# Two transformer layers with mixtures of experts: layer 0's low weight halves on VectorE alone, and layer 1's gathers two experts ahead

### What is the reference?

```python
# layer 0: every expert takes its 400 best tokens (n = 1600 tokens, h = 512, ff = 2048)
S = jax.nn.sigmoid(xt @ Wg).T
G, I = jax.lax.top_k(S, k)
ex = xt[I]
hid = jax.nn.gelu(jnp.einsum('ekh,ehf->ekf', ex, W1) + b1[:, None, :], approximate=False)
out = (jnp.einsum('ekf,efh->ekh', hid, W2) + b2[:, None, :]) * G[..., None]
new_x = jnp.zeros_like(xt).at[I.reshape(-1)].add(out.reshape(-1, h))

# layer 1: every token goes to its best expert, up to 200 slots each (ff = 512), as gathers and scatters
h = jax.nn.relu(jnp.einsum('ecd,edf->ecf', expert_in, W1) + b1[:, None, :])
eo = jnp.einsum('ecf,efd->ecd', h, W2) + b2[:, None, :]
```

### What does the change do?

In layer 0, GpSimd's subtraction for w2 is removed and VectorE makes it right behind the one for w1; GpSimd keeps only the gathers and scatters. In layer 1, rows_from and xg grow from two buffers to four, two gathers stand at the start of GpSimd's program, and the gather of expert e + 2 is issued in expert e; the turn of the next expert comes after the first product of the second tile, and its split at the same place. GpSimd still makes layer 1's w2 low halves. In both layers the hardware loop is written out, expert by expert.

```diff
 # layer 1: ffn_stage
+    XR = 4
+    TURN_AT = 1
-        rows_from = st.sb("rows_from", [NQ, 2, NS], U32)
+        rows_from = st.sb("rows_from", [NQ, XR, NS], U32)
-        xg = st.sb("xg", [NQ, 2, NS, TABLE_W], F32)
+        xg = st.sb("xg", [NQ, XR, NS, TABLE_W], F32)
-        def experts(eng, program):
-
-            with eng.Fori(0, E // 2 - 1) as i:
-                for ep in range(2):
-                    program(i * 2 + ep, ep, i, False)
-            for ep in range(2):
-                program(E - 2 + ep, ep, E // 2 - 1, True)
+        def experts(program):
+
+            for e in range(E):
+                program(e, e % 2, e // 2, e >= E - 2)
...
-                gather(0, 0)
+                gather(0)
+                gather(1)
                 w2_low(0, 0)
 
                 def program(e, ep, i, last):
                     for q in range(NQD):
-                        if q == 0 and ahead(ep, last):
-                            gather(e + 1, 1 - ep)
+                        if q == 0 and e + 2 < E:
+                            gather(e + 2)
...
-                        if q == NQD // 2 and ahead(ep, last):
-                            x_high(e + 1, 1 - ep)
+                            if q == NQD // 2 and f == TURN_AT and ahead(ep, last):
+                                x_high(e + 1, 1 - ep)
...
-                        if q == NQD // 2 and ahead(ep, last):
-                            x_low(e + 1, 1 - ep)
+                            if q == NQD // 2 and f == TURN_AT and ahead(ep, last):
+                                x_low(e + 1, 1 - ep)
...
                                 for c in range(DC)]).then_inc(h_done, 1)
+                            if q == NQD // 2 and f == TURN_AT and ahead(ep, last):
+                                turn(e + 1)
                             if before is not None:
                                 second(*before)
                             before = (q, f)
-                        if q == NQD // 2 and ahead(ep, last):
-                            turn(e + 1, 1 - ep, i + 1 + ep)
                     second(*before)
...
 # layer 0: ffn_stage_turned (its loop is written out in the same way)
-                def w2_low(n, par):
-                    for c in range(FQ):
-                        pool.wait_ge(w2_hi_d, n * FQ + c + 1)
-                        nc.gpsimd.tensor_tensor(w2_lo[:, par, c], w2_raw[:, par, c], f32(w2_hi[:, par, c]),
-                                                ALU.subtract).then_inc(w2_lo_d, 1)
...
                 gather(0, 0)
-                w2_low(0, 0)
 
                 def program(e, ep, i, last):
-                    for q in range(NQD):
-                        if q < NQD - 1 or ahead(ep, last):
-                            w2_low(e * NQD + q + 1, (ep * NQD + q + 1) % 2)
-                        if q == 0 and before(i, ep):
-                            wait_first(pool, scattered, (e - 1) * (16 * NS), passed)
-                            scatter(e - 1, 1 - ep)
-                        if q == 0 and ahead(ep, last):
-                            gather(e + 1, 1 - ep)
+                    if before(i, ep):
+                        wait_first(pool, scattered, (e - 1) * (16 * NS), passed)
+                        scatter(e - 1, 1 - ep)
+                    if ahead(ep, last):
+                        gather(e + 1, 1 - ep)
...
-                def w1_low(n, par, c):
+                def w_low(n, par, c):
                     dve.wait_ge(w1_hi_d, n * FQ + c + 1)
                     nc.vector.tensor_tensor(w1_lo[:, par, c], w1_raw[:, par, c], f32(w1_hi[:, par, c]),
                                             ALU.subtract).then_inc(w1_lo_d, 1)
+                    dve.wait_ge(w2_hi_d, n * FQ + c + 1)
+                    nc.vector.tensor_tensor(w2_lo[:, par, c], w2_raw[:, par, c], f32(w2_hi[:, par, c]),
+                                            ALU.subtract).then_inc(w2_lo_d, 1)
...
                             if q < NQD - 1 or ahead(ep, last):
-                                w1_low(e * NQD + q + 1, (ep * NQD + q + 1) % 2, f)
+                                w_low(e * NQD + q + 1, (ep * NQD + q + 1) % 2, f)
```

More of the change, by code:

```diff
@@ L1350, in ffn_stage @@
         rows_to_set = st.sem("rows_to_set")
-        rows_set, gathered = st.sem("rows_set"), [st.sem(f"gathered{i}") for i in range(2)]
+        rows_set, gathered = st.sem("rows_set"), [st.sem(f"gathered{i}") for i in range(XR)]
         x_turned, x_hi, x_lo = st.sem("x_turned"), st.sem("x_hi"), st.sem("x_lo")
@@ L1398, in program, with gather @@
                                          ).then_inc(b2_in[ep], 16)
-                experts(sp, program)
+                experts(program)
             @block.gpsimd
             def _(pool):
-                def gather(e, par):
+                def gather(e):
+                    par = e % XR
                     nc.gpsimd.tensor_copy(rows_from[:, par], slot_rows[:, bass.ds(e * NS, NS)]).then_inc(rows_set, 1)
@@ L1437, in program @@
                             in_=y_val[:, s], in_offset=None, compute_op=ALU.add).then_inc(scattered, 16)
-                experts(pool, program)
+                experts(program)
                 wait_first(pool, scattered, E * (16 * NS), passed)
@@ L1473, in program @@
                                 w_high((u + 1) % 2, i * NQD + (u + 1) // 2 + 1, f)
-                        if q == NQD // 2 and ahead(ep, last):
-                            x_high(e + 1, 1 - ep)
-                experts(act, program)
+                            if q == NQD // 2 and f == TURN_AT and ahead(ep, last):
+                                x_high(e + 1, 1 - ep)
+                experts(program)
             @block.vector
@@ L1515, in program, with turn @@
                         dve.wait_ge(y_biased, e * NS + s + 1)
-                        gate = xg[:, ep, s, bass.ds(e + D, 1)]
+                        gate = xg[:, e % XR, s, bass.ds(e + D, 1)]
                         nc.vector.tensor_scalar(y_val[:, s], y_val[:, s], gate, None, ALU.mult).then_inc(y_ready, 1)
-                experts(dve, program)
+                experts(program)
             @block.tensor
             def _(pe):
-                def turn(e, par, gathers):
-                    pe.wait_ge(gathered[par], gathers * (16 * NS))
+                def turn(e):
+                    par = e % XR
+                    pe.wait_ge(gathered[par], (e // XR + 1) * (16 * NS))
                     for s in range(NS):
@@ L1532, in turn @@
                         last.then_inc(x_turned, 1)
-                turn(0, 0, 1)
+                turn(0)
                 def program(e, ep, i, last):
@@ L1568, in program @@
                             before = (q, f)
-                        if q == NQD // 2 and ahead(ep, last):
-                            turn(e + 1, 1 - ep, i + 1 + ep)
                     second(*before)
-                experts(pe, program)
+                experts(program)
 def ffn_stage_turned(nc, tag, ident, table, acc, slot_rows, w1, b1_cols, w2, b2_cols, slots, act_func):
@@ L1632, in before @@
         def before(i, ep):
-            return not isinstance(i, int) or i * 2 + ep > 0
+            return i * 2 + ep > 0
         with nc.Block() as block:
@@ L1774, in _ @@
                 for c in range(FQ):
-                    w1_low(0, 0, c)
+                    w_low(0, 0, c)
                 x_low(0, 0)
@@ L1812, in turn @@
                         pe.wait_ge(x_lo, e * NS + max(s - 1, 0))
-                        if s < 2 and (not isinstance(e, int) or e > 1):
+                        if s < 2 and e > 1:
                             pe.wait_ge(y_ready, (e - 1) * NS - 1 + s)
```

### What does the profiler show before the change?

One profiled execution on the slowest core, in us unless ns is written; L12 is line 12 of the kernel. 1 busy time (PEld: TensorE's weight loads), 2 busy tenths in 40 slices (PEclk: granted clock), 3 DMA queues, 4 the chain that ended last, 5 costly groups with the idle time before them and its releaser, 6 DMA issues. The chain is left out here.

```text
span 4286.6 us, 60489 instructions
## 1 busy us (share of the span) xinstructions
PE 3723.5 (87%) x22074; PEld 3420.5 (80%) x22074; DVE 2509.1 (59%) x4887; ACT 1996.8 (47%) x3942; POOL 418.8 (10%) x341
## 2 busy tenths in 40 slices
PE   5799999987999999764699899569999999997557
PEld 4799999986999999643699899559999999996345
DVE  4477767763666666536433333246777777775555
ACT  2355555543555555311344444225666656653133
POOL 0000000000000000020234333200000000000225
PEclk9899999987999999786799999879999999996768
DMA  3644444424334333132344433343233233220344
GB/s 112 206 132 140 159 148 137 136 68 139 108 107 131 113 109 109 49 95 73 116 129 122 125 114 114 76 147 95 66 98 95 66 98 95 66 70 19 105 148 120
DMA packets 272635, 466.90 MB, mean 109 GB/s; under 512 B 49220, under 2 KB 181444, under 8 KB 260076
## 3 DMA queue, kind: packets, MB, share of 16 engines
q1 hardware_dynamic: 259308, 443.43, 33.5%
q0 software_dynamic: 13056, 19.86, 2.3%
HBM read 290.35 MB, written 101.76 MB: 91 GB/s over the span
## 5 line engine op out<-in xcount | busy, mean ns | idle before, releaser
L734 ACT ACTIVATE a_work<-a_sc,a_neg_max 100x722 f32<-100x722 f32 x497 | 429.1, 863 | 659.5 <-DVE a_neg_max L814 659.5
L68 PE MATMUL a_up<-a_wv_hi,a_c_lo 128*121 128x512 f32 x1152 | 475.8, 413 | 78.1 <-DVE a_wv_lo L774 78.1
L68 PE MATMUL a_up<-a_c_hi,a_wk_lo 128*128 128x362 f32 (+1 forms) x1536 | 523.1, 341 | 0.0
L68 PE MATMUL a_up<-a_c_lo,a_wk_hi 128*128 128x362 f32 (+1 forms) x1536 | 504.3, 328 | 0.0
L68 PE MATMUL a_up<-a_c_hi,a_wk_hi 128*128 128x362 f32 (+1 forms) x1536 | 503.4, 328 | 0.0
L814 DVE TENSOR_REDUCE a_neg_max<-a_sc 100x1 f32<-100x722 f32 x497 | 449.4, 904 | 47.8 <-PE a_sc L659 47.3
L68 PE MATMUL a_up<-a_wv_lo,a_c_hi 128*121 128x512 f32 x1152 | 456.3, 396 | 0.0
L68 PE MATMUL a_up<-a_wv_hi,a_c_hi 128*121 128x512 f32 x1152 | 455.7, 396 | 0.0
L821 DVE TENSOR_TENSOR a_pt<-a_tp,a_pt 121x600 fp32r<-121x600 f32 x512 | 397.9, 777 | 91.0 <-ACT a_pt L740 82.2
L718 ACT ACTIVATE a_kx<-a_up,a_bk 128x362 fp32r<-128x362 f32 (+1 forms) x768 | 387.4, 561 | 127.4 <-PE a_up L68 127.1
L667 PE MATMUL a_tp<-ident,a_work 100*121 100x100 f32 x3072 | 420.1, 274 | 15.4 <-DVE a_work L806 15.4
(11 more groups left out here) (279 smaller groups left out, 7522.0 us busy)
## 6 DMA issues: line engine op xcount, KB each, us to landing
f_w_raw<-in_L_w SPq DMA_DIRECT2D x80, 1024.0 KB
a_c_hi<-ctx_parts SPq DMA_DIRECT2D x32, 1452.0 KB, 6.9
a_c_lo<-ctx_parts SPq DMA_DIRECT2D x32, 1452.0 KB, 11.4
a_q_in<-queries SPq DMA_DIRECT2D x512, 50.0 KB, 2.2
a_c_raw<-in_ctx_t SPq DMA_DIRECT2D x16, 1452.0 KB, 6.6
ctx_parts<-a_c_hi SPq DMA_DIRECT2D x16, 1452.0 KB, 4.9
ctx_parts<-a_c_lo SPq DMA_DIRECT2D x16, 1452.0 KB, 8.8
a_kx<-a_k_low SPq DMA_DIRECT2D x256, 90.5 KB, 2.2
```

The lines of the kernel that those rows point to most:

```text
L68: last = nc.tensor.matmul(out, w, m, start=(first and n == 0), stop=(final and n == len(todo) - 1))
L734: nc.scalar.activation(probs[:, k % 2, 0:NK].rearrange("p (a n) -> p a n", a=2), scores_at(k, last)[0:NQ, :, 0:KH], ACT.Exp, bias=neg_max[ ...
```

### What were the times without the change?

| | |
|---|---|
| median of three runs | 4282.99 us (4279.65 to 4283.15) |
| profiled execution | 4288.38 us, span 4286.6 us |
| busy over the span | PE 87%, DVE 59%, ACT 47%, POOL 10% |
| layer 0's feed-forward, 2078 to 2745 us: first w2 low half on GpSimd, last | 2077.1, 2716.1 us |
| layer 1's feed-forward, 4124 to 4287 us: first w2 low half on GpSimd, last | 4136.8, 4257.5 us |
| one w2 low half on GpSimd, median | 1312 ns (layer 0), 1266 ns (layer 1) |
| one w1 low half on VectorE, median and longest | 684 and 4098 ns (layer 0), 693 and 1751 ns (layer 1) |

### What was predicted before the run?

TensorE was taken to bound layer 0's feed-forward stage, and GpSimd's cycle with its burst to set layer 1's period. 4283 - 45 - 6 - 8 = about 4224 us; predicted 4225 us, 8 times in 10 between 4208 and 4245.

### Did it help?

New time over old: 0.9884, so faster.

The kernel after takes 4233.05 us, median of four runs (4230.69 to 4237.68), against 4283.07 us for the one before on the same chip: ratio 0.9884, 95% interval 0.9867 to 0.9901, so 50 us or 1.16% less. The profiled executions differ by 55.9 us of span. About 5 of them lie ahead of layer 0's feed-forward stage, where the programs are the same: its first weight load is issued at 2063.7 us before and at 2058.4 after. That is spread between runs and not the change.

A forecast was written before the change was run, and what follows sets the result against it.

The forecast's parts named there:

- The main cause: Layer 0: GpSimd's burst of four w2 low halves, 4.96 us, stretches VectorE's h_lo to 4.45 us; TensorE waits 4.13 us.
- The stalls: Layer 0: six TensorE waits behind GpSimd's burst, with the slower clock after them; removing them gives back some 45 us.
- The clock: TensorE's restart after a stall: granted clock 0.55 for 7 us, costing about 3.2 us, six times over another 19.
- room for a second subtraction per tile: Layer 0's VectorE: the moved subtraction costs about 0.68 us per tile, where it idles 3.17 us.
- The danger named: Layer 0's VectorE: delays h_lo or w1 halves 1.5 us every quad, eating 48 us; about 4300 us; chance of slower 0.03.
- The loop's jump: Layer 0's expert loop: writing it out gives back about 4 us.
- A few us more: Split at the start of layer 0's stage, stretched by the same collision: a few us more back.
- Layer 1: Layer 1's earlier gather and turn give 8 us; GpSimd's scatter, gather and burst go on setting its period.

### Why was the prediction right, and which of its terms were off?

The kernel came out 50 us faster, 4233.05 us, where 4225 us were forecast and 4208 to 4245 given as the range. The direction and the mechanism held; the terms were sized less well, and that the sum came out closer than they did is in part luck.

The main cause is as forecast: in layer 0, in six of the eight experts, GpSimd made four w2 halves back to back, 4.96 us, behind its scatters and gathers, and VectorE's subtraction for h_lo, 0.57 us otherwise, took 4.45 to 5.18 us under it; TensorE then waited 4.1 to 5.0 us for w1's halves and restarted at a lower granted clock (0.55 to 0.76 over the next 7 us). Two runs show that the burst is the cause. With GpSimd's subtractions put back into the kernel after, as work nobody waits for, the six waits were back at 4.86 to 5.46 us each and it took 4287.2 us, all of the gain lost; a part of that loss is not the burst's, since there single GpSimd subtractions too stretched VectorE's w2 halves, from 0.69 to 1.78 us. With GpSimd keeping its subtractions in the kernel before, but taking one scatter or gather between two of them, it took 4249.5 us, 35.2 us less than the kernel before. Moving the subtraction to VectorE alone gave 4249.65 us, 35.0 us less. So 35 of the 50 us are the burst's.

The Trainium skill, "SBUF — State Buffer", section "SBUF: two separate sides", says that VectorE and GpSimd share one pair of SBUF ports under an exclusive lock, and that a VectorE operation with two SBUF inputs is then fully blocked by a GpSimd operation that started first, for the whole instruction. The trace of the kernel before agrees on the block: h_lo reads two SBUF tiles, began at 2197.06 us inside the burst of 2196.11 to 2201.07 us, and ended at 2201.51 us. It differs on the length, since the block lasted over the rest of four instructions. Beside a single GpSimd subtraction (2135.27 to 2136.58 us, in the kernel that does it for nobody) VectorE's w2 half, begun at 2135.35, ended at 2137.13 us, so there the block was one instruction long.

Point by point:
- The stalls were put at 45 us: 29.9 us of waiting and 3.2 us of clock for each of six, which add to 49. This term was too large: moving the subtraction alone shortened layer 0's stage by 36.5 us and the time by 35.0 us. Of the 29.9 us, 5.2 us stayed in that run, mostly waits of about 0.3 us at the start of a quad that belong to no burst; so 24.7 us of waiting came back. The clock gave back less than counted: TensorE's busy time over the stage fell from 608.3 to 597.2 us, 11.1 us or about 1.8 per stall. The forecast had taken one stall's clock for all six, and it was the deepest: over the 7 us from the six restarts the granted clock was 0.55, 0.69, 0.76, 0.69, 0.76 and 0.76, and worked out as the forecast did it, 7 us times what is missing to 1.00, that makes 12.5 us and not 19.
- That VectorE has room for a second subtraction per tile held: with it, in layer 0 TensorE's waits for w1's halves total 4.4 us over 17 quads, and h_lo is never over 578 ns. The danger named, 1.5 us of delay in every quad, did not come.
- The loop's jump was put at 4 us. With the loops alone written out the kernel took 4275.4 us, 9.3 us less (interval about 5 to 13), of which the trace shows 7.3 us in layer 0. The term was too small.
- A few us more were expected at the start of layer 0's stage, where the first halves are split. Of that little is seen: from the first weight load to the first product it is 21.9 us before (2063.7 to 2085.6) and 21.1 after (2058.4 to 2079.5).
- Layer 1 was put at 8 us, with the burst and its stretched h_lo still setting the rhythm of its experts. The rhythm stayed, and the term was too large: its stage became 5.2 us shorter, about 2 of them already with the loops alone. The earlier gathers took away 13.3 us of waiting for gathered rows, and 12.1 us came back as waiting for h_lo (7.9 to 20.0 us), as GpSimd still does scatter, gather and four subtractions in a row there. The bursts are 16.9 us apart after (4115.20 to 4182.83 us over four) and were 17.3 on the mean before (4167.07 to 4253.78 us over five). That this burst is what bounds layer 1 is read from the traces; no run took it away there.

The errors lean both ways, so the sum is closer than its terms: 45, 4, 2 and 8 forecast; 35.0 and 9.3 us measured, each by a kernel with that change alone; and 50.0 - 35.0 - 9.3 = 5.7 us left for layer 1's gathers and turn, of a size that the runs' spread does not resolve.

### What carries over to other kernels?

When VectorE's short operation takes several times its usual length, look for what GpSimd runs in the same microseconds, and for what piled up its queue: here eight indirect DMAs ahead of four subtractions made a burst of 5 us, and spreading them was worth as much as moving the work away. A single GpSimd subtraction is not harmless everywhere either: a VectorE subtraction that started just behind one took 1.78 us in place of 0.69. An engine that is busy a tenth of the time, and whose results nobody waits for, can still set the pace. A wait taken away in front of a closed cycle (layer 1's gathers) can come back as a wait for the next link.

### What was not expected of the hardware?

By the timelines VectorE holds GpSimd up as well; no run was made to test it. In the kernel after, the second scatter of an expert takes 3.70 us instead of 1.6 (2164.62 to 2168.32 us): VectorE's five subtractions ran without a gap from 2163.88 to 2166.86 us, and the scatter ended about 1.5 us behind them, its usual length. It is so in each of seven experts, 3.70 to 3.75 us, and 3.69 to 4.00 us with the subtraction moved alone, while the last expert, with no subtractions after its gating, has 1.56. In the kernel before the longest scatter took 2.05 us. TensorE waits for none of them, so it costs no time here.

A loop over experts that is jumped once within layer 0 cost 7.3 us of its stage, by one profile with it and one without. TensorE's waits on "issue", where the profile shows no other cause, account for 3.9 us of it, shorter waits for w1's halves for 2.2, and 1.1 us is less busy time.
